# Four mixture-of-experts layers beside attention: layers 1 to 3 go from all four experts to rows sorted by expert

## What was changed

Layer 0 stays as it was, in 8 steps, with all loops unrolled. For layers 1 to 3 the rows are split into two halves of 2048; each half of each layer is a pass, six passes, the halves taking turns. Before a pass GpSimd scatters every normalised row twice, by indirect DMAs of 128 rows, to a buffer in DRAM that is sorted by the chosen expert. A pass then takes 19 slots of 256 rows, always 19, which is enough for 4096 places and the padding of four experts. For each slot the sync engine reads the row and the expert from a table that VectorE has computed, loads the rows, loads the expert's weights (packed in DRAM during layer 0) if they are not there yet, and stores the results. When all results of a pass are stored, GpSimd gathers two result rows for each row, 32 gathers for a half, and VectorE adds them with their weights. Norm, choice, ranks and indices of the next pass (the other half) are computed within the slots, as are the attention, one batch per 6 slots, and what remains of the exact norm.

```diff
...
+    HT = NT // 2
+    CAP = HT * P
+    W = 2 * P
+    NS = (2 * CAP + E * (W - 1)) // W
+    NP = 2 * (L - 1)
+    ROWS = E * CAP + 4 * W
+    NPAIR = HT // 2
+    GROUPS = ((0, 4), (4, 8))
+    NQ = len(GROUPS)
+    CYC = 6
+    RING = 8
+    EXD = 4
...
+    xs_d = [nc.dram_tensor(f"xs_d{h}", (ROWS, D), fp32).ap() for h in range(2)]
+    ys_d = [nc.dram_tensor(f"ys_d{h}", (ROWS, D), fp32).ap() for h in range(2)]
+    pk1_d = nc.dram_tensor("pk1_d", ((L - 1) * E, P, W1C), fp32).ap()
+    pk2_d = nc.dram_tensor("pk2_d", ((L - 1) * E, P, W2C), fp32).ap()
...
+            zeros = xs[:].rearrange("p i t h -> p (i t h)")
+            for t in xs_d + ys_d:
+                sp.dma_start(t.rearrange("(p a r) h -> p a (r h)", p=P, r=6),
+                             zeros.unsqueeze(1).to_broadcast([P, ROWS // (6 * P), 6 * D])).then_inc(ld_zero, 16)
+            for m in range((L - 1) * E):
+                sp.dma_start(pk2_d[m, :, 0:FC * D].rearrange("p (c h) -> p c h", h=D),
+                             w2_dram[1 + m // E, m % E].rearrange("(c p) h -> p c h", p=P)).then_inc(ld_pk2, 16)
+                sp.dma_start(pk2_d[m, :, FC * D:W2C],
+                             b2_dram[1 + m // E, m % E].partition_broadcast(P)).then_inc(ld_pk2, 16)
...
+            def entry(s, what, top):
+                p, k = divmod(s, NS)
+                return sp.value_load(tab[p % 2][0:1, k, what:what + 1], min_val=0, max_val=top)
+            def load_wb1(s):
+                p = s // NS
+                if s % NS == 0:
+                    sp.wait_ge(dve_tab, p + 1)
+                if s >= 2:
+                    sp.wait_ge(act_gelu, 2 * s - 2)
+                e, new = entry(s, 1, E - 1), entry(s, 2, 1)
+                sp.dma_start(wb1[s % 2][:].bitcast(fp32),
+                             pk1_d[p // 2 * E:p // 2 * E + E][bass.ds(e, 1)].rearrange("o p f -> p (o f)"),
+                             cond=(new != 0)).then_inc(ld_wb1[s % 2], 16)
+            def load_wb2(s):
+                p = s // NS
+                if s >= 2:
+                    sp.wait_ge(dve_ys, s - 1)
+                e, new = entry(s, 1, E - 1), entry(s, 2, 1)
+                sp.dma_start(wb2[s % 2][:],
+                             pk2_d[p // 2 * E:p // 2 * E + E][bass.ds(e, 1)].rearrange("o p f -> p (o f)"),
+                             cond=(new != 0)).then_inc(ld_wb2[s % 2], 16)
+            def load_xs(s):
+                p = s // NS
+                if s % NS == 0:
+                    sp.wait_ge(scat[p % 2], 16 * 2 * HT * (p // 2 + 1))
+                if s >= 3:
+                    sp.wait_ge(pe_tx, s - 2)
+                row = entry(s, 0, ROWS - W)
+                sp.dma_start(xs[:, s % 3],
+                             xs_d[p % 2][bass.ds(row, W), :].rearrange("(t p) h -> p t h", p=P)
+                             ).then_inc(ld_xs[s % 3], 16)
+            def store_y(s):
+                p = s // NS
+                sp.wait_ge(dve_ys, s + 1)
+                row = entry(s, 0, ROWS - W)
+                sp.dma_start(ys_d[p % 2][bass.ds(row, W), :].rearrange("(t p) h -> p t h", p=P),
+                             ysb[:, s % 3]).then_inc(st_y[s % 3], 16)
...
+            for p in range(NP):
+                g0 = p * NS
+                load_xs(g0)
+                load_xs(g0 + 1)
+                load_wb2(g0 + 1)
+                load_xs(g0 + 2)
+                load_wb1(g0 + 2)
+                for k in range(NS):
+                    g = g0 + k
+                    if k > 0:
+                        store_y(g - 1)
+                        if g + 1 < NP * NS:
+                            load_wb2(g + 1)
+                    if k + 3 < NS:
+                        load_xs(g + 3)
+                    if k + 1 < NS and g + 3 < NP * NS:
+                        load_wb1(g + 3)
...
+            def gelu(s):
+                for i in range(2):
+                    act.wait_ge(pe_hid, 2 * s + i + 1)
+                    if i == 0 and s >= 2:
+                        act.wait_ge(pe_ys, s - 1)
+                    for f in (2 * i, 2 * i + 1):
+                        ins = A.activation(hid[s % 2][:, f, 0:W], bank[(2 * s + i) % NH_PS][:, (f % 2) * W:(f % 2 + 1) * W],
+                                           ACT.Gelu, bias=wb1[s % 2][:, 2 * F + f:2 * F + f + 1].bitcast(fp32))
+                    ins.then_inc(act_gelu, 1)
+            def keep_hi(s, c):
+                if s >= 2:
+                    act.wait_ge(pe_hid, 2 * s - 2)
+                return A.copy(xT_hi[s % 2][:, 0:W], tx_ps[:, c * W:(c + 1) * W])
...
+            def gather(r, t):
+                use = ((r - 2) * HT + t) // RING
+                if use > 0:
+                    pool.wait_ge(dve_new, (((r - 2) * HT + t - RING) // 2) + 1)
+                for k in range(2):
+                    G.indirect_dma_start(
+                        out=gy[:, t % RING, k], out_offset=None, in_=ys_d[r % 2][:, :],
+                        in_offset=bass.IndirectOffsetOnAxis(ap=idx[r % 2][:, k, t:t + 1], axis=0)
+                    ).then_inc(gath[t % RING], 16)
+            def scatter(r, t):
+                pool.wait_ge(dve_xh, r * HT + t + 1)
+                for k in range(2):
+                    G.indirect_dma_start(
+                        out=xs_d[r % 2][:, :],
+                        out_offset=bass.IndirectOffsetOnAxis(ap=idx[r % 2][:, k, t:t + 1], axis=0),
+                        in_=xh[:, t], in_offset=None).then_inc(scat[r % 2], 16)
+            def r_deviation(r, q):
+                a, z = 2 * GROUPS[q][0], 2 * GROUPS[q][1]
+                pool.wait_ge(dve_rve, ranked(r, q))
+                G.tensor_tensor(r_sd[:, a:z], r_ve[:, a:z], half[:, a:z], ALU.pow).then_inc(pool_rsd, 1)
+            def scatter_group(r, q):
+                pool.wait_ge(dve_idx, ranked(r, q))
+                for t in range(2 * GROUPS[q][0], 2 * GROUPS[q][1]):
+                    scatter(r, t)
+            def gather_all(r):
+                for i in range(3):
+                    pool.wait_ge(st_y[i], 16 * stored((r - 1) * NS, i))
+                for t in range(HT):
+                    gather(r, t)
+                    if t == 3 and r - 2 + EXD < NG:
+                        exact_root(norm2, 2 * (r - 2 + EXD) + 2)
+                    if r < NP and t == HT - 4:
+                        r_deviation(r, 0)
...
+            for p in range(NP):
+                r = p + 1
+                if r >= 2:
+                    gather_all(r)
+                else:
+                    r_deviation(r, 0)
+                if r < NP:
+                    r_deviation(r, 1)
+                    scatter_group(r, 0)
+                    pool.wait_ge(dve_idx, ranked(r, 1))
+                    for t in range(2 * GROUPS[1][0], HT):
+                        scatter(r, t)
+                        if t == HT - 4 and p + EXD < NG:
+                            exact_root(var, 2 * (p + EXD) + 1)
+            gather_all(NP + 1)
...
+            def r_combine(r, j):
+                h = r % 2
                 for k in range(2):
-                    own(V.tensor_copy(parts[:, :, k].bitcast(fp32r), comb[s][:]))
+                    if k > 0:
+                        own.wait()
+                    for t in (2 * j, 2 * j + 1):
+                        s_t = state[:, tile_of(r, t)]
+                        if k == 0:
+                            dve.wait_ge(gath[t % RING], 32 * (((r - 2) * HT + t) // RING + 1))
+                        ins = V.scalar_tensor_tensor(s_t, gy[:, t % RING, k], cw[h][:, k, t:t + 1], s_t,
+                                                     ALU.mult, ALU.add)
+                        own(ins, dve_new) if k == 1 and t == 2 * j + 1 else own(ins)
...
+            def keep_lo(s, c):
+                dve.wait_ge(act_tx, s + 2 if s % NS == 0 else s + 1)
+                if s >= 2:
+                    dve.wait_ge(pe_hid, 2 * s - 2)
+                own(V.tensor_tensor(xT_lo[s % 2][:, 0:W], tx_ps[:, c * W:(c + 1) * W],
+                                    xT_hi[s % 2][:, 0:W].bitcast(fp32), ALU.subtract), dve_lo)
+            def keep_y(s):
+                p, k = divmod(s, NS)
+                r = p + 1
+                dve.wait_ge(pe_ys, s + 1)
+                if s >= 3:
+                    dve.wait_ge(st_y[s % 3], 16 * (s // 3))
...
+            def routing(p, k, early):
+                r = p + 1
+                if early:
+                    j = k - 1
+                    if 0 <= j < NPAIR:
+                        if r >= 2:
+                            r_combine(r, j)
+                        if r < NP:
+                            r_moments(r, 2 * j, 2)
+                if r >= NP:
+                    return
+                for q in range(NQ):
+                    z, ts = GROUPS[q][1], tiles(q)
+                    if early:
+                        if k == z + 3:
+                            r_choose(r, q)
+                        if k == z + 4:
+                            r_argument(r, q)
```

(290 more changed lines are left out.)

1227 lines of the change are left out of this document (661 added, 566 removed).

## The computation

```python
# x: (16, 256, 128); 4 layers, 4 experts, hidden width 512, top 2
def _moe_layer(x, rw, rb, g, b, w1, b1, w2, b2):
    logits = jnp.einsum('bsh,he->bse', x, rw) + rb
    probs = jax.nn.softmax(logits, axis=-1)
    vals, idx = jax.lax.top_k(probs, K)
    vals = vals / vals.sum(axis=-1, keepdims=True)
    mu = x.mean(axis=-1, keepdims=True)
    xc = x - mu
    xhat = xc * jax.lax.rsqrt((xc * xc).mean(axis=-1, keepdims=True) + EPS)
    xe = xhat[None] * g[:, None, None, :] + b[:, None, None, :]
    h = jax.nn.gelu(jnp.einsum('ebsh,ehf->ebsf', xe, w1) + b1[:, None, None, :], approximate=False)
    y = jnp.einsum('ebsf,efh->ebsh', h, w2) + b2[:, None, None, :]
    expert_out = x[None] + y
    comb = jnp.einsum('bsk,bske->bse', vals, jax.nn.one_hot(idx, E, dtype=x.dtype))
    return jnp.einsum('bse,ebsh->bsh', comb, expert_out)

# attention: per batch the 27 rows of largest norm are the queries (16 heads of 8),
# their results replace those rows; all other rows get the mean of the batch
xn = _layernorm(x)
out = x + attention(xn, ...) + four _moe_layer calls, one after the other, from xn
```

## The kernel as it stood

| | us |
|---|---|
| median of 3 runs | 1074.03 (1072.81 to 1074.23) |
| span of the profiled execution | 1071.7 |

### Its profile

The page is one execution under the profiler, slowest core; times in us unless marked ns, Lnnn a source line. Parts: engine busy times, 40 slices in busy tenths (PEclk is TensorE's granted clock), DMA queues, the critical chain, the costliest instruction groups (busy, mean ns, idle before and its releaser), DMA issues.

```text
span 1071.7 us, 19976 instructions
## 1 busy us (share of the span) xinstructions
PE 1047.7 (98%) x7093; PEld 914.8 (85%) x7093; DVE 734.3 (69%) x2878; ACT 481.4 (45%) x886; POOL 139.8 (13%) x225
## 2 busy tenths in 40 slices
PE   4999999999899999999999999999999999999998
PEld 2989898589889888998888888888888888888887
DVE  7878787479777777889656655665766556655665
ACT  3445455243244444333555354535453545354534
POOL 4111111111111110112001100110111001100110
PEclk8999999999999999999999999999999999999999
DMA  9400000000000000000000000000000000000000
GB/s 277 129 1 0 0 0 0 1 1 2 1 1 0 0 0 0 1 2 1 1 2 0 0 0 0 0 1 1 1 1 11 11 0 10 10 10 0 10 12 10
DMA packets 14197, 13.58 MB, mean 13 GB/s; under 512 B 1200, under 2 KB 10052, under 8 KB 14148
## 3 DMA queue, kind: packets, MB, share of 16 engines
q1 hardware_dynamic: 12908, 11.86, 3.8%
q10 hardware_dynamic: 1240, 1.08, 0.4%
HBM read 10.84 MB, written 2.10 MB: 12 GB/s over the span
## 4 chain that ended last, share of the span: by engine, by line
PE 93%; DVE 5%; DMA 1%; issue 0%; SPq 0%; ACT 0%; DVEq 0%; ACTq 0%
PE bank L1181 42%; PE bank L1170 11%; PE bank L1172 11%; PE bank L1171 11%; PE bank L1219 3%; PE bank L1156 2%; PE bank L1255 1%; PE bank L1148 1%; PE bank L1142 1%; PE bank L1128 1%; PE bank L1229 1%; PE bank L1235 1%; PE bank L1237 1%; PE bank L1141 1%; PE bank L1248 1%; DMA raw<-in_L_ffn_w 1%
## 5 line engine op out<-in xcount | busy, mean ns | idle before, releaser
L1181 PE MATMUL bank<-w,hid 128*128 128x128 f32 x4096 | 482.2, 277 | 0.0
L1181 PEld LDWEIGHTS bank<-w,hid 128*128 128x128 f32 x4096 | 471.5, 192 | 11.3 <-issue 5.5
L454 ACT ACTIVATE hid<-bank,bias_l 128x512 f32<-128x512 f32 x512 | 341.4, 688 | 244.0 <-PE bank L1172 240.8
L854 DVE SCALAR_TENSOR_TENSOR grp<-bank,comb,grp 128x128 f32<-128x128 f32 x512 | 144.2, 344 | 192.9 <-PE bank L1181 190.8
L1170 PE MATMUL bank<-xT_hi,w_hi 128*128 128x512 f32 x512 | 217.0, 424 | 2.8 <-ACT hid L454 2.8
L1172 PE MATMUL bank<-xT_hi,w_lo 128*128 128x512 f32 x512 | 203.8, 398 | 0.0
L1171 PE MATMUL bank<-xT_lo,w_hi 128*128 128x512 f32 x512 | 203.4, 397 | 0.0
L1170 PEld LDWEIGHTS bank<-xT_hi,w_hi 128*128 128x128 f32 x512 | 97.1, 190 | 31.0 <-ACT hid L454 10.5
L1172 PEld LDWEIGHTS bank<-xT_hi,w_lo 128*128 128x128 f32 x512 | 97.1, 190 | 23.5
L1171 PEld LDWEIGHTS bank<-xT_lo,w_hi 128*128 128x128 f32 x512 | 97.7, 191 | 17.1
L407 ACT ACTIVATE th<-arg 128x16 f32<-128x16 f32 x33 | 7.1, 217 | 197.1 <-DVE arg L824 197.1
(11 more groups left out here) (197 smaller groups left out, 1182.1 us busy)
## 6 DMA issues: line engine op xcount, KB each, us to landing
raw<-in_L_ffn_w SPq DMA_DIRECT2D x4, 1024.0 KB, 8.4
x_in<-in_L_attn_x SPq DMA_DIRECT2D x8, 256.0 KB, 8.9
out<-x_in SPq DMA_DIRECT2D x7, 256.0 KB, 2.3
out<-x_in SPq DMA_DIRECT2D x4, 64.0 KB, 1.6
proj<-in_L_attn_in_proj_w SPq DMA_DIRECT2D x1, 192.0 KB, 4.8
proj<-in_L_attn_out_w SPq DMA_DIRECT2D x1, 64.0 KB, 5.1
dev<-in_L_ffn_b SPq DMA_DIRECT2D x3, 8.0 KB
raw<-in_L_ffn_w SPq DMA_DIRECT2D x3, 0.5 KB, 13.4
```

The costliest lines, as they stand in the source:

```text
L454: nc.scalar.activation(hid[e % 2][:, f, :], h_ps[e][f][:], ACT.Gelu, bias=bias_l[:, e * FC + f:e * FC + f + 1],).then_inc(act_h[f], 1)
L854: ins = V.scalar_tensor_tensor(grp[s][:, t], y_ps[e % 2][:, t * D:(t + 1) * D], comb[s][:, t, e:e + 1], grp[s][:, t], ALU.mult, ALU.add)
L1181: ins = T.matmul(y_ps[e % 2][:, t * D:(t + 1) * D], hid[e % 2][:, f, t * P:(t + 1) * P], w2[:, e, f], start=(f == 0), stop=(f == FC - 1))
```

## On the chip

The edit cost 4.3% of the run time.

The kernel took 1119.63 us (median of 4 runs, 1117.74 to 1120.55) against 1073.42 us before: a ratio of 1.0429, 95% interval 1.0414 to 1.0444. The prediction was 985 us, faster, with 1100 us as its upper end. The profiled execution has a span of 1118.8 us.

A forecast was written before the change was run, and what follows sets the result against it. VectorE's lumps, awaited by TensorE at one result buffer, were taken to set 5.6 us a slot, above TensorE's own 4.6 us. 290 + 6 x 106 + 5 x 6 + 45, rounded down, gave 985 us; range 885 to 1100 us.

The forecast's parts named there:

- Single prices: Matmuls of 256 columns at half the distance of 512 (0.23 us); 16 float32 ones 1.8 us; combining additions 0.34 us each.
- The tail: After the last pass: 32 open gathers at 1.03 us each, after a store's landing of 1.6 us, about 45 us.
- TensorE's work in a pass: Layers 1 to 3: 4.6 us of TensorE a slot, 87 us for a pass of 19 slots; not expected to bound.
- the 666 us forecast: Passes with their seams in layers 1 to 3: 6 x 106 + 5 x 6 us.
- Attention: About 4.3 us a batch, from steps of 30.4 us without attention and 34.7 us with it.
- What holds TensorE up: In the passes, TensorE waits for VectorE's lumps (90 us a pass) at one result buffer: 5.6 us a slot.
- A seam between passes: Between passes results land, rows come back and are transposed: about 6 us each, five times.
- Layer 0: About 40 us of setup and 8 steps of some 31 us, near 290 us with the extra packing.
- The rounding: The sum of all terms rounded down a little, to 985 us, for a lighter first and last pass.
- The rival that would make it slower: Indirect DMAs hold GpSimd 2 us, 64 a pass take 135 us and bound; near 1120 us; chance of slower 0.18.

## Looking back

### Why the prediction was wrong

**The main cause.** Sorting the rows takes 187 us of work off TensorE in layers 1 to 3 (794 to 607 us busy), and more than that comes back elsewhere: 140 us more in which TensorE stands still within the passes, 49 us without a matmul behind the last slot, 45 us of a longer setup and layer 0. The largest single piece that a run could take out is the sync engine's queue, which reads a table and issues the loads for each slot: with constants in place of the six table reads of a slot, and so without the weight loads that were skipped, 0.09 us each, the kernel took 1063.4 us, 56 us less and 1.1% faster than the kernel before (0.9855 to 0.9917); with the next pass's first rows also loaded ahead of the last store, 1042.3 us (0.9700 to 0.9743). One read more in each slot cost 37 us. So the reads, with the skipped loads, turn the sign; with them gone TensorE still has nothing to do for 108 us of the passes.

Two steps of the prediction failed. TensorE's work for a slot was priced too low, with all of it at the full clock and with attention too cheap, and the sync engine's queue was not in the sum at all.

**Single prices: right.** At the full clock, matmuls of 256 columns were taken at half the distance of 512 and start 0.12 us apart; 16 float32 ones take 1.8 us; the combining additions 0.35 us. The tail was put at 45 us and measured 49.2.

**TensorE's work in a pass: wrong, the main mis-sized term.** It was put at 4.6 us a slot, 524 us in 114 slots; the passes hold 607 us of it, 83 us more. That is nearly all of the 87.5 us by which the passes with their seams, the stretches from one pass to the next, exceeded the 666 us forecast. About half of it, by the estimate below, is the clock, which the sum left at its full level, as the kernel before had it in these layers (1.00). In the passes the granted clock was 0.50, the 1.2 GHz level, for 116 us, and TensorE was busy for 94 of them. One such stretch, behind a seam, and the sum of all 22 (windows of the kernel after, PE the first busy time):

```profile
568.53:578.77 10.24, 6.96 (x30) 6.22 (x31) 3.01 (x13) 3.28 (x9) 7.26 (x8) 0.50 0.39 117
...
sum 115.91, PE 93.74 PEld 87.26 DVE 55.62 ACT 35.76 POOL 61.59; mean PE 4.26 PEld 3.97 DVE 2.53 ACT 1.63 POOL 2.80
```

Ahead of the matmuls in the stretch shown TensorE had waited for rows:

```profile
570.17 0.66 PE L1686 MATMUL bank<-ident,xs 128*128 128x128 f32 x2 [5.88 <-DMA xs<-xs_d]
```

Its matmuls of 256 columns then start 0.21 us apart instead of 0.12. By these distances some 40 of the 94 us are the clock's, and 47 if all work takes twice as long there: an estimate. With the first rows loaded early and nothing else changed, TensorE was busy for 70 us at 0.50 instead of 94, and for 597 us in all instead of 607.

The other half is work that was priced too low. Attention was taken at 4.3 us a batch from the additions counted in two windows of 260 us, but the first window reached into the steps with attention. Two steps without it and one with it, read from the start of the same instruction in the trace of the kernel before, would have shown 28 and 35.7 us, so 7.7 us a batch:

```profile
86.16 0.68 DVE L841 CAST combT<-bank 12x512 fp32r<-12x512 f32 x1 [0.73 <-issue]
113.36 0.68 DVE L841 CAST combT<-bank 12x512 fp32r<-12x512 f32 x1 [0.91 <-PE bank L1148]
142.01 0.68 DVE L841 CAST combT<-bank 12x512 fp32r<-12x512 f32 x1 [0.47 <-issue]
...
640.71 0.68 DVE L841 CAST combT<-bank 12x512 fp32r<-12x512 f32 x1 [1.14 <-PE bank L1148]
676.39 0.68 DVE L841 CAST combT<-bank 12x512 fp32r<-12x512 f32 x1 [1.13 <-PE bank L1148]
```

16 batches at 3.4 us more are 54 us. Part of that came back: of the 1.4 us a slot for transposes, logits and attention about 0.8 were left for the first two, and counted from start to start at the full clock these took about 0.5 us. The 12 matmuls into the hidden layer took some 1.55 us instead of 1.4, which adds 17.

**What holds TensorE up: the size right, the name wrong.** The sum held 144 us of standing still in the passes (1 us a slot and 6 us a seam), near the 147 us measured, but gave the slots' share to VectorE; that the sizes meet is luck. VectorE's work in a pass was put at 90 us and measured 75 (448 in six). With 40 us of it left out the passes lost only 14 us. What TensorE waited for was mostly rows from DRAM: 81 of the 147 us, 22.5 us with constants in place of the table reads, 122 us with one read more in each slot. The forecast took the sync engine's stream as free: six register reads and four issues, 5.7 us of a slot of 6.06.

**A seam between passes: put at 6 us, measured at 12.** From the last result of a pass to the first of the next 16 to 19.5 us go by, against 6 us for a slot. Loading the first rows ahead of the last store saved 16 us over five seams, 10 of them as busy time of TensorE, whose granted clock rose from 0.92 to 0.95. What is left looks like the refill, rows to transposes, copies, hidden layer, gelu and outputs, each behind the other; no run isolates it.

**Layer 0: put at 290 us with setup, measured at 316.** The packing of weights was called extra and hardly priced: 40 and 8 x 31 are 288 without it. With ten of twelve packings left out the kernel took 1104.4 us, 15 us less, as much as VectorE's work there fell. The other part isn't isolated by a run; the trace has 13.7 us in which TensorE waits for the first rows.

**The rounding: right for the last pass alone.** The sum itself gave 1001 us, and 16 were taken off for a lighter first and last pass. The last ran at 5.48 us a slot, some 12 us less than a pass at the 6.17 us of the first five; the first, at 6.19, was not lighter.

**The rival that would make it slower: right in its time by luck, wrong in its mechanism.** It gave 1120 us if an indirect DMA held GpSimd for 2 us, so that GpSimd became the bound. An indirect DMA held it for 0.96 to 0.98 us, and the next issue came 0.3 us behind, so 64 take some 80 us of a pass of 126:

```profile
570.65 0.96 POOL L769 DMA_INDIRECT w<-ys_d,idx  x1 [0.30 <-issue]
```

With the same gathers and scatters the passes fell to 113 us each once the table reads were constants and the first rows came early, so GpSimd was not what held them at 126. The Trainium skill, "DMA: Bandwidth & Descriptors", under "Latency and other measured facts", puts the first byte of a DMA whose descriptors GpSimd makes at about 1 us and lays that to making them; the 0.96 to 0.98 us for which GpSimd was held are near it, while the time to the first byte isn't in this trace.

**Open.** With constants and early rows 90 us of standing still are left in the passes. The trace puts about 37 of them on VectorE's attention steps and 46 on waits that the profile doesn't name; no run parted them.

### What to carry to other kernels

Work taken off the busiest engine is worth only what the engines feeding it can follow: list, for each slot of the new loop, every queue's instructions, the register reads of a sync queue included, beside the new, shorter slot. A serial stage that is cut into passes through DRAM pays at each seam, at the start and at the end; price those first. Price the work of an engine that will stand still more often at the clock that it was granted behind such gaps, not only at the full one. And measure what an overlapping task costs from steps with and without it, not from a window that may hold both.

### What the runs showed of the hardware

A table entry read into a register of the sync engine took 0.26 to 0.36 us in most of the 684 reads (median 0.27), with a register operation of 0.15 us behind it; with the gaps some 0.5 us, more than the 0.35 to 0.40 us of issuing the DMA that it is for. A weight load that is skipped still took 0.09 us of the queue. The Trainium skill, "DMA: Bandwidth & Descriptors", under "Latency and other measured facts", puts the floor of a `tensor_load` at about 600 ns. This trace doesn't agree: the load itself took less than half of that, and load, register operation and gaps together some 0.5 us.

TensorE's busy time for the same matmuls is not fixed. In the passes of this kernel it was 607 us with 116 us at a granted clock of 0.50, and 597 us with 75 us at it in the run whose first rows were loaded early, with the same 4442 matmuls.
